# Three score buffers beside one working bank in attention, and a feed-forward whose third layer runs on eight array tiles

**Trace summary.** One profiled execution on the slowest core, in us unless ns is written; L12 is line 12 of the kernel. 1 busy time (PEld: TensorE's weight loads), 2 busy tenths in 40 slices (PEclk: granted clock), 3 DMA queues, 4 the chain that ended last, 5 costly groups with the idle time before them and its releaser, 6 DMA issues.

```text
span 303.2 us, 8211 instructions
## 1 busy us (share of the span) xinstructions
PE 270.1 (89%) x2888; PEld 119.0 (39%) x2888; DVE 199.9 (66%) x764; ACT 237.7 (78%) x337; POOL 82.4 (27%) x241
## 2 busy tenths in 40 slices
PE   4069899999999999999999999999998999998990
PEld 3042343434434344344443444434343322222890
DVE  5577467676676765767657677563244567799884
ACT  2158889898898988989889898897875777776565
POOL 6331231513315133141431414321011000042263
PEclk9999999999999999999999999999999999999996
DMA  4204235161442506426053340632200156533025
GB/s 107 64 1 91 53 67 105 41 138 27 94 97 78 104 19 136 89 49 139 17 104 82 81 98 17 121 75 53 64 0 1 45 132 138 125 85 69 27 76 177
DMA packets 56918, 23.40 MB, mean 77 GB/s; under 512 B 42656, under 2 KB 53824, under 8 KB 56896
## 3 DMA queue, kind: packets, MB, share of 16 engines
q1 hardware_dynamic: 56896, 23.12, 34.2%
HBM read 4.90 MB, written 2.10 MB: 23 GB/s over the span
## 4 chain that ended last, share of the span: by engine, by line
PE 45%; DVE 25%; ACT 13%; issue 11%; POOL 2%; DMA 1%; DVEq 0%; POOLq 0%; SPq 0%; ACTq 0%
PE S L661 6%; PE MA L373 5%; ACT probs_past L809 5%; PE O L560 5%; PE O L553 5%; PE S L448 5%; PE MA L586 3%; PE S L487 3%; DVE cY L1246 3%; DVE square L988 2%; PE S L478 2%; DVE turned L997 2%; ACT probs_late L809 2%; DVE heads L1110 2%; ACT qkvg L787 2%
## 5 line engine op out<-in xcount | busy, mean ns | idle before, releaser
L809 ACT ACTIVATE probs_late<-S 128x1024 f32<-128x1024 f32 x64 | 62.5, 1038 | 8.2 <-PE S L458 8.2
L809 ACT ACTIVATE probs_past<-S 128x1024 f32<-128x1024 f32 x64 | 62.1, 1024 | 6.4 <-PE S L448 5.2
L809 ACT ACTIVATE probs_early<-S 128x1024 f32<-128x1024 f32 x32 | 31.0, 1021 | 8.4 <-PE S L487 8.4
L547 PE MATMUL O<-probs_past,values 128*32 128x512 f32 x256 | 34.5, 611 | 0.7
L553 PE MATMUL O<-probs_late,values 128*32 128x256 f32 x512 | 34.3, 385 | 0.0
L1342 POOL TENSOR_TENSOR minus_half_sum<-sum_eps,minus_half 128x40 f32<-128x40 f32 x16 | 4.3, 268 | 104.2 <-DVE estimate L1016 104.2
L1025 DVE TENSOR_TENSOR roped<-rotated,rstd 128x128 f32<-128x128 f32 x64 | 12.2, 250 | 30.9 <-POOL rstd L1357 30.9
L1246 DVE SCALAR_TENSOR_TENSOR cY<-coup,ratio,Y 128x256 f32<-128x256 f32 x48 | 25.1, 565 | 7.9 <-ACT coup L891 7.9
L458 PE MATMUL S<-qk 32*64 32x256 bf16 x512 | 29.4, 292 | 0.9 <-ACT probs_past L809 0.4
L661 PE MATMUL S<-X,cn_w 128*128 128x512 f32 x48 | 25.3, 629 | 1.0 <-DVE X L1252 1.0
L373 PE MATMUL MA<-w_proj,xT_in 128*128 128x224 f32 x64 | 18.9, 424 | 4.5 <-DMA xT_in<-in_xT 3.9
(11 more groups left out here) (172 smaller groups left out, 544.4 us busy)
## 6 DMA issues: line engine op xcount, KB each, us to landing
Y<-X SPq DMA_DIRECT2D x48, 128.0 KB, 2.3
xT_in<-in_xT SPq DMA_DIRECT2D x16, 128.0 KB, 2.5
x_res<-in_x SPq DMA_DIRECT2D x16, 128.0 KB, 2.1
out<-result SPq DMA_DIRECT2D x8, 256.0 KB, 2.3
qk<-parts SPq DMA_TRANSPOSE x15, 4.9
future_in<-in_future SPq DMA_DIRECT2D x1, 128.0 KB, 2.1
w_o<-in_w_o SPq DMA_DIRECT2D x2, 64.0 KB, 2.0
cn_w<-in_cn_w SPq DMA_DIRECT2D x2, 64.0 KB, 2.4
```

What stands on the lines that cost most here:

```text
L547: mm = pe.matmul(O[32 * g:32 * g + 32, :], values[p][:, 0, g, s, at:at + 32], probs_past[:, s, g, :], start=m == 0, stop=False)
L809: act.activation(dst, S[n % 2][:, :, :], ACT.Exp).then_inc(exp_done[n], 1)
```

**Starting point.**

- median of 3 runs: 305.38 us (305.05 to 306.28)
- profiled execution, its own time: 305.05 us
- its span in the trace: 303.2 us
- granted TensorE clock, mean: 0.991

**Computes.**

```python
# x: (16, 256, 128); 16 query heads on 4 key/value heads, head size 8, halves of 4 numbers
q, k = rotary(rms_norm(x @ Wq.T)) * q_gain, rotary(rms_norm(x @ Wk.T))
v = (x @ Wv.T) * sigmoid(x @ Wg.T)
a1 = causal_softmax(q1 @ k1.T * scale) @ v;  a2 = causal_softmax(q2 @ k2.T * scale) @ v
y = concat([a1 - lam * a2, a1 + lam * a2]) @ Wo.T
x = layernorm(x + y)
g = sigmoid(gelu(gelu(mean(x) @ gc_w1 + b) @ gc_w2 + b) @ gc_w3 + b)   # one number a batch
out = x
for _ in range(3):
    h = gelu(out @ cn_w1 + cn_b1)      # 128 -> 128
    h = gelu(h @ cn_w2 + cn_b2)        # 128 -> 64
    h = gelu(h @ cn_w3 + cn_b3)        # 64 -> 32
    t = sigmoid(h @ cn_w4 + cn_b4)     # 32 -> 1
    coupling = 0.1 + adaptive_range * (0.7 * g + 0.3 * t - 0.5) * 2
    out = out + coupling * twist(out)  # twist: quarters of the features swapped, with signs
result = layernorm(x + out)
```

**Patch.** The score tiles go through three PSUM buffers (`TILE_BUFFER`), and each waits for the tile that had its buffer before (`TILE_BEFORE`). The third buffer takes the two banks `MB` and `MA`; projection, turns of `x1`, outputs and heads, and output projection share the one bank `M` within the loop, each waiting until the one before it has been read out. The `late` tiles are scored in pairs, and the order on TensorE, ScalarE and VectorE is changed. In the feed-forward the third layer's two matmuls of 512 columns become eight of 256 columns on tiles of 64 rows by 32 columns; the tokens of two blocks are mixed by it, so states are addressed in two layouts (`spread` or not) in turn. GpSimd summed the two states of half 1 (L1396), while half 0 was summed by two matmuls. Now VectorE sums half 0 one cycle earlier (`add_states`), so that its last state already is the whole sum and is turned by plain transposes; half 1 adds state, state and product in three matmuls, the product last. Statistics and shifts are interleaved otherwise, and the last group's result is shared by VectorE and ScalarE.

```diff
+TILE_BUFFER = (0, 1, 2, 0, 1, 2, 0, 1, 0, 2)
+TILE_BEFORE = (8, 7, 9, 0, 1, 2, 3, 4, 6, 5)
...
+def block_batches(j, spread):
+    c, m = divmod(j, 2)
+    return [4 * c + (2 * n + m if spread else 2 * m + n) for n in range(2)]
+def block_of(tile, h, j, spread):
+    c, m = divmod(j, 2)
+    at = h * TOK // 2 + c * 4 * SEQ
+    half = tile[:, at:at + 4 * SEQ]
+    if spread:
+        return half.rearrange("p (a m n) -> p m a n", a=2, m=2)[:, m, :, :]
+    return half.rearrange("p (m a n) -> p m a n", a=2, m=2)[:, m, :, :]
...
+def enters_spread(u):
+    return u // 2 % 2 == 1
+def leaves_spread(u):
+    return not enters_spread(u)
...
-        S = [ps(f"S{i}", [128, 2, R * 128]) for i in range(2)]
+        S = [ps(f"S{i}", [128, 2, R * 128]) for i in range(3)]
         O = ps("O", [128, R * 128])
-        MA = ps("MA", [128, 512])
-        MB = ps("MB", [128, 512])
-        MC = ps("MC", [128, 512])
-        Z_BANKS = (MB[:, :], MA[:, :], O[:, :], MC[:, :])
-        BACK_BANKS = (S[0][:, 0, :], S[0][:, 1, :], S[1][:, 0, :], S[1][:, 1, :], MB[:, :], MA[:, :], O[:, :], MC[:, :])
-        MB16 = MB[:, :].bitcast(BF16)
-        MC16 = MC[:, :].bitcast(BF16)
+        M = ps("M", [128, 512])
+        MB, MA, MC = S[2][:, 0, :], S[2][:, 1, :], M[:, :]
+        Z_BANKS = (MB, MA, O[:, :], MC)
+        BACK_BANKS = (S[1][:, 0, :], S[1][:, 1, :], S[0][:, 0, :], S[0][:, 1, :], MB, MA, O[:, :], MC)
...
+        def back_chunk(f, t):
+            bank = BACK_BANKS[0 if f == 7 and t >= 2 else f]
+            return bank[:, t * 128:(t + 1) * 128]
...
-            def swap_halves(src, at, done):
-                sp.dma_start(Y[0:64, at], src[64:128, at]).then_inc(done, 16)
-                sp.dma_start(Y[64:128, at], src[0:64, at]).then_inc(done, 16)
+            def swap_halves(u, j):
+                h = u % 2
+                to, of = block_of(Y, h, j, leaves_spread(u)), block_of(X, h, j, leaves_spread(u))
+                sp.wait_ge(X_done[j], u + 1)
+                sp.dma_start(to[0:64], of[64:128]).then_inc(Y_loaded[h][j], 16)
+                sp.dma_start(to[64:128], of[0:64]).then_inc(Y_loaded[h][j], 16)
...
             def bank_free(b, n):
-                if n >= 2:
-                    pe.wait_ge(exp_done[n - 2], b + 1)
+                before = TILE_BEFORE[n]
+                if before < n:
+                    pe.wait_ge(exp_done[before], b + 1)
                 else:
-                    reach(pe, exp_done[len(TILES) - 2 + n], b)
+                    reach(pe, exp_done[before], b)
...
-            def late_first(b, p, n):
-                bank_free(b, n)
-                late_part(p, n, True)
-                late_mask(n)
-            def late_rest(b, p, n):
-                bank_free(b, n + 1)
-                late_part(p, n, False).then_inc(scores_done[n], 1)
-                late_part(p, n + 1, True)
-                late_mask(n + 1)
-                late_part(p, n + 1, False).then_inc(scores_done[n + 1], 1)
+                    past_scores(p, S[TILE_BUFFER[m]], s, h).then_inc(scores_done[m], 1)
+            def late_pair(b, p, n):
+                for m in (n, n + 1):
+                    bank_free(b, m)
+                for m in (n, n + 1):
+                    late_part(p, m, True)
+                for m in (n, n + 1):
+                    late_mask(m)
+                for m in (n, n + 1):
+                    late_part(p, m, False).then_inc(scores_done[m], 1)
...
-            def turn_outputs(b):
+            def turn_outputs(b, project_more, bank=M):
                 pe.wait_ge(n_["o_ready"], b + 1)
                 reach(pe, n_["X0_ready"], b if not isinstance(b, int) or b < BATCH - 1 else b - 1)
+                if project_more:
+                    pe.wait_ge(n_["qkvg_ready"], b + 4)
...
-            def turn_heads(b, projected_more):
+            def turn_heads(b, bank=M):
                 pe.wait_ge(n_["heads_done"], b + 1)
-                reach(pe, n_["summed_done"], b)
-                if projected_more:
-                    pe.wait_ge(n_["qkvg_ready"], b + 4)
...
-            def turn_x1(b, bank=MB):
+            def turn_x1(b, project_more, bank=M):
                 pe.wait_ge(n_["x1_ready"], b + 1)
+                reach(pe, n_["summed_done"], b + 1)
+                if project_more:
+                    pe.wait_ge(n_["qkvg_ready"], b + 5)
...
                 weigh(b, p, 0)
-                late_first(b, p, 4)
+                late_pair(b, p, 4)
                 if not first and not second:
-                    turn_x1(b - 2)
-                late_rest(b, p, 4)
+                    turn_x1(b - 2, project_more)
                 weigh(b, p, 1)
+                late_pair(b, p, 6)
                 if not first:
-                    turn_outputs(b - 1)
-                late_first(b, p, 6)
-                late_rest(b, p, 6)
+                    turn_outputs(b - 1, project_more)
                 weigh(b, p, 2)
-                if not first:
-                    turn_heads(b - 1, project_more)
                 early_pair(b, p, 8)
                 if not first:
+                    turn_heads(b - 1)
+                weigh(b, p, 3)
+                if not first:
                     output_projection(b - 1)
-                weigh(b, p, 3)
...
-                reach(pe, tanh_done[0], u)
+                for j in range(2):
+                    reach(pe, tanh_done[j], u)
                 for c in range(2):
-                    mm = pe.matmul(MB[64 * c:64 * c + 64, :], cn_w3[:, :], h2[:, c * 512:(c + 1) * 512],
-                                   start=True, stop=True)
+                    for half in range(2):
+                        for j in range(2):
+                            rows, to = slice(64 * j, 64 * j + 64), 32 * (2 * c + half)
+                            at = c * 512 + half * 256
+                            mm = pe.matmul(S[2][to:to + 32, j, 0:256], cn_w3[rows, 32 * j:32 * j + 32], h2[rows, at:at + 256],
+                                           start=True, stop=True)
...
-            def turn_back(f, tiles=range(4)):
-                if f < 4:
-                    pe.wait_ge(X_done[f], 2 * CYCLES - 1)
-                    pe.wait_ge((gelu2_done[0], gelu2_done[1], gelu1_done[1], gelu1_done[1])[f], 2 * CYCLES)
-                else:
-                    pe.wait_ge(n_["sums_ready"], f - 3)
-                    pe.wait_ge(n_["gain_diag_ready"], 1)
-                    pe.wait_ge(cY_done[f - 4], 2 * CYCLES)
-                    pe.wait_ge(tanh_done[f - 4], 2 * CYCLES)
-                bank = BACK_BANKS[f]
-                for t in tiles:
-                    at = f * 512 + t * 128
-                    cols = bank[:, t * 128:(t + 1) * 128]
-                    pe.matmul(cols, X0[:, at:at + 128], ident[:, :], start=True, stop=False)
-                    if f < 4:
-                        mm = pe.matmul(cols, X[:, at:at + 128], ident[:, :], start=False, stop=True)
-                    else:
-                        mm = pe.matmul(cols, cY[:, f - 4, t * 128:(t + 1) * 128], gain_diag[:, :], start=False, stop=True)
-                if t == 3:
-                    mm.then_inc(n_["turned_back"], 1)
+            def chunk(tile, f, t):
+                return block_of(tile, f // 4, f % 4, True)[:, t // 2, t % 2 * 128:t % 2 * 128 + 128]
+            def turn_sums(f):
+                pe.wait_ge(X_done[f], 2 * CYCLES - 1)
+                pe.wait_ge((gelu1_done[1], gelu1_done[1], gelu2_done[0], gelu2_done[1])[f], 2 * CYCLES)
+                for t in range(4):
+                    mm = pe.transpose(back_chunk(f, t), chunk(X, f, t), ident[:, :])
+                mm.then_inc(n_["turned_back"], 1)
+            def turn_states(f):
+                pe.wait_ge(tanh_done[f - 4], 2 * CYCLES)
+                if f == 7:
+                    pe.wait_ge(n_["result_ready"], 1)
+                for t in range(4):
+                    fresh = t == 0 or f == 7 and t == 2
+                    pe.matmul(back_chunk(f, t), chunk(X0, f, t), ident[:, :], start=fresh, stop=False)
+                    pe.matmul(back_chunk(f, t), chunk(X, f, t), ident[:, :], start=False, stop=False)
+            def turn_product(f):
+                pe.wait_ge(n_["gain_diag_ready"], 1)
+                pe.wait_ge(cY_done[f - 4], 2 * CYCLES)
+                for t in range(4):
+                    whole = t == 3 or f == 7 and t == 1
+                    mm = pe.matmul(back_chunk(f, t), cY[:, f - 4, t * 128:(t + 1) * 128], gain_diag[:, :], start=False, stop=whole)
+                mm.then_inc(n_["turned_back"], 1)
...
-            turn_back(0, range(2))
+            turn_sums(0)
             dense3(5)
-            turn_back(0, range(2, 4))
+            turn_sums(1)
             spread_z(5)
-            for f in range(1, 8):
-                turn_back(f)
+            turn_sums(2)
+            turn_sums(3)
+            turn_states(4)
+            turn_states(5)
+            for f in range(4, 8):
+                turn_product(f)
+                if f < 6:
```

(133 more changed lines are left out.)

64 lines of the change are left out of this document (32 added, 32 removed).

**Predicted.** TensorE was taken to bound attention. Gains of 10 us there, 2 in the third layer, 2 from GpSimd's sum and 2 at the end made 16, less 2 for unforeseen waits: 291 us, range 284 to 299.

**After the run.** Change in run time: -7.7%.

| | before | after |
|---|---|---|
| median | 305.83 us (305.05 to 308.24, 4 runs) | 283.39 us (283.17 to 283.96, 4 runs) |
| ratio | 1 | 0.9233 (95% interval 0.9188 to 0.9278) |
| profiled execution, its own time | 305.05 us | 283.17 us |
| its span | 303.2 us | 281.4 us |

A forecast was written before the change was run, and what follows sets the result against it.

The forecast's parts named there:

- attention: Attention, bounded by TensorE, gains 10 us; ScalarE's idle time leaves room for it.
- The late pair: Attention, tiles 6 and 7: paired far parts leave four steps of five, 0.25 us less twice a batch, 8 us.
- Waits taken back: Attention: of TensorE's idle 7.4 us, a third buffer and later turn of the heads take back some 3 us.
- The single bank: Attention: the one working bank makes TensorE wait for its readers, perhaps 1 us in all.
- The strongest counter-case: Attention: bank uses and a queued heads copy stop TensorE 1.5 us a batch; 24 lost against 18, 311 us; slower 0.06.
- The feed-forward: Feed-forward: third layer on eight tiles gives 2 us, removing GpSimd's sum of states another 2 us.
- The third layer: Feed-forward: eight tiles with half the columns take 0.55 us instead of 1.01, five times: 2 us.
- GpSimd's sum: Feed-forward: without it four blocks of VectorE's products could save 4 us, but TensorE's pace takes half: 2 us.
- The end: Kernel's end: interleaving hides one or two VectorE waits for a GpSimd root, and the last result is shared: 2 us.
- The 2 us taken off for waits not foreseen: Whole kernel: 2 us subtracted from the 16 us of summed gains.

**Why the prediction was right in direction and too small.**

The forecast was 291 us with a range of 284 to 299; the kernel takes 283.39 us, just below the range, a gain of 22.4 us against 14. The main cause of the measured outcome is attention: of the 21.8 us by which the trace's span shrank it gave 16.84 us, where 10 us had been forecast. It got faster because a third score buffer lets TensorE score the late tiles in pairs and turn the heads later without standing for ScalarE. With those two orders put back and the three buffers kept, the kernel took 295.33 us, 11.9 us more. With the new orders kept and two buffers it took 332.49 us, 49 us more and slower than the old kernel; with both old orders and two buffers it took 312.45 us. So the new orders save 11.9 us with three buffers and cost 20.0 us with two.

**The late pair: right in size, in part by luck.** A pair of late score tiles was scored in five sets of matmuls, about 0.24 us each; the prediction expected one set less, 8 us in all. With the late tiles alone put back in the old order the kernel took 291.23 us: 7.8 us. The saving was larger in the trace, 1.18 to 0.84 us a pair, since two sets went and not one: both masks now run as one set too, eight matmuls in 0.34 us where two sets of four took 0.23 us each. But 0.12 us a batch of it came back as a wait behind the first pair. If a set takes a fixed time and an equal time for each matmul, the 0.11 us for four masks more leave an estimated 0.12 us fixed. The Trainium skill, TensorEngine Tiling (Array Packing), section Tiling Modes, says that a change of the tiling mode drains TensorE. A pair now changes the form of the array twice between its sets, where it had been four times; the trace agrees in sign, but no run here separates the drain from other fixed costs of a set.

**Waits taken back: this step failed.** The prediction looked for waits only in TensorE's idle time in attention, 7.4 of 200 us, and granted "some 3 us" of it to the third buffer and the later turn of the heads together. The idle time did not fall at all (8.2 of 185 us afterwards), and yet far more than 3 us came back. With the turn of the heads put back alone (the output projection and the copy of the heads moved along) the kernel took 286.68 us, 3.3 us more. With both orders put back and the three buffers kept, the feed-forward still began 4.45 us earlier than in the old kernel (220.37 against 224.82 us). The idle column can't bound such a gain, because the old timeline had a wait for an exponential inside the busy time: the first two tiles of a batch held TensorE for 0.58 us and now hold it for 0.33 us. This one goes with the third buffer: with both old orders the two tiles take 0.34 us with three buffers and 0.58 us with two, 3.8 us over 16 batches. How the rest of the 4.45 us arose, beside a new wait for the copy of the weighed values, is not separated. Nor is the third buffer worth a fixed sum: with both old orders the kernel lost 17.1 us when it went back to two, because the turn of `x1` and the copy of the projection, moved to suit three buffers, no longer fill the gaps that two leave. One buffer more in the old kernel with nothing else changed was not tried.

**The single bank: a cost that didn't come.** The prediction took off 1 us for waits on it. In the new trace, from 20 to 205 us, TensorE has no idle time before the projection, the turns or the output projection; its one new wait in each batch, 0.28 us, is for the copy of the weighed values, another bank. The strongest counter-case had the output projection stand 1.5 us in each batch for a copy of the heads queued behind an exponential. The copy did queue there (exponential from 100.20, copy from 101.12 to 101.50 us), but the new order weighs for 1.00 us between the turn and the output projection, which starts at 101.67. (The 18 us gained in that case's sum are one more than the forecast's own terms make without the bank's 1 us.)

**The feed-forward: right in sum, by two errors that cancel.** The third layer on eight tiles takes 0.59 us from its start to the next one's (235.22 to 235.81) where two tiles took 1.01 us: 0.42 us, and 2.08 us in the first five of the six half cycles, against 2 forecast for five.

```profile
235.22 0.66 PE L716 MATMUL S<-h,cn_w 64*32 64x256 f32 x16
235.81 1.12 PE L692 MATMUL S<-X,cn_w 128*128 128x512 f32 x2
```

The sixth gave 1.97 us. GpSimd's sum was forecast at 2 us, but in the old kernel it held TensorE up only at this half cycle's first layer: from that layer's start to the next one's it was 3.10 us before, with a wait for a state, and is 1.92 us now, 1.18 us less. First the old kernel, then the new one:

```profile
272.80 1.13 PE L661 MATMUL S<-X,cn_w 128*128 128x512 f32 x2
274.88 1.10 PE L661 MATMUL S<-X,cn_w 128*128 128x512 f32 x2 [0.95 <-DVE X L1252]
275.90 1.08 PE L671 MATMUL S<-h,cn_w 128*64 128x512 f32 x4
```

```profile
253.88 1.98 PE L692 MATMUL S<-X,cn_w 128*128 128x512 f32 x4
255.80 1.08 PE L702 MATMUL S<-h,cn_w 128*64 128x512 f32 x4
```

The other 0.79 us lie between the second and the fourth layer, in the third layer and the fewer transposes around it together. With such a sum on GpSimd added to the new kernel it took 285.96 us, 2.6 us more; there the sum also holds up VectorE's own sums. VectorE's products had been 2.60 us apart and are now 1.58 us apart. The Trainium skill, GPSIMD Engine Reference, section Specifications, says that GpSimd shares its SBUF interfaces with VectorE, with contention for VectorE instructions that have two SBUF inputs. The products are such instructions, and the traces agree: a pair takes 0.88 us alone and 1.90 us beside a sum.

**The end: less than forecast, 0.91 of 2 us.** VectorE's stalls for the root did go, all but the last one of 1.16 us. But half 1 now needs three matmuls for each chunk of 128 tokens where it had two, and the chain of waits of the new kernel (start, us, what) runs on TensorE until the statistics of the seventh of the eight groups:

```profile
266.22 0.89 PE S L789 x8
...
268.90 0.89 PE S L789 x8
...
271.58 0.91 PE O L789 x8
272.51 0.90 DVE f_stats L1323 x4
```

Also, the last result is done at 277.6 us and the span ends at 281.4, 3.8 us later, where it had been 2.8 us (300.4 to 303.2); there are twice as many stores of half the size, but no run here shows whether that is the cause.

The 2 us taken off for waits not foreseen had nothing to answer to. From 14 us to the 21.8 us of the span the terms are: attention 6.84 us more, these 2 us, the third layer with the transposes around it 0.87 us more, GpSimd's sum 0.82 us less and the end 1.09 us less.

**What to carry to other kernels.**

Where one engine fills buffers that another reads, a third buffer is worth what order it allows: here the new orders, pairs above all, saved 11.9 us with three buffers and cost 20.0 us with two. Don't take an engine's idle time as the cap of what an order can give back: here it did not fall, and attention became 16.84 us shorter. Measure from start to start, since waits and fixed costs hide within busy rows. A sum on GpSimd that seems free beside the chain may double the time of VectorE's instructions that run beside it, as here from 0.88 to 1.90 us.

**What the runs showed of the hardware.**

A set of eight small matmuls on separate array tiles takes hardly longer than one of four: 0.25 against 0.23 us (32 by 64 tiles, 256 columns, 16-bit), and eight 64 by 64 masks on four tiles take 0.34 us. The third layer in 32-bit went from 1.01 to 0.59 us with sixteen instructions where there had been four, so the number of instructions did not limit it. GpSimd's sum of 128 by 512 took 1.45 us where VectorE's takes about 0.65 us (two in 1.29 us).
